# Cross-attention and a mixture of experts on one core: the bias of the second batch moves from a matmul to VectorE, and the scores are turned in one product

**Trace summary.** One profiled execution on the slowest core, in us unless ns is written; L12 is line 12 of the kernel. 1 busy time (PEld: TensorE's weight loads), 2 busy tenths in 40 slices (PEclk: granted clock), 3 DMA queues, 4 the chain that ended last, 5 costly groups with the idle time before them and its releaser, 6 DMA issues.

```text
span 328.6 us, 6101 instructions
## 1 busy us (share of the span) xinstructions
PE 321.5 (98%) x2219; PEld 216.8 (66%) x2219; DVE 252.4 (77%) x398; ACT 213.8 (65%) x310; POOL 271.0 (82%) x183
## 2 busy tenths in 40 slices
PE   7899999999999999999999999999999999999996
PEld 6676665565748475656657484757594649888785
DVE  6989579989869796979687786969666366589475
ACT  2566587684949494856758495959443745587963
POOL 5749999998978996998788888879798799688673
PEclk9999999999999999999999999999999999999999
DMA  5370000101020111011010101110101106300531
GB/s 141 95 204 0 2 0 8 46 20 32 4 64 4 49 19 33 4 35 31 21 34 19 34 18 35 18 33 5 36 6 31 32 4 177 112 2 0 151 127 47
DMA packets 23730, 14.28 MB, mean 43 GB/s; under 512 B 13579, under 2 KB 18889, under 8 KB 23701
## 3 DMA queue, kind: packets, MB, share of 16 engines
q1 hardware_dynamic: 23405, 13.76, 16.0%
q10 hardware_dynamic: 296, 0.13, 0.1%
HBM read 13.15 MB, written 0.74 MB: 42 GB/s over the span
## 4 chain that ended last, share of the span: by engine, by line
PE 91%; DVE 3%; ACT 2%; issue 1%; DMA 1%; POOL 1%; DVEq 0%; ACTq 0%
PE xo L602 23%; PE sc L578 22%; PE sc L487 6%; PE sc L488 5%; PE sc L489 5%; PE mx L528 3%; PE xo L528 3%; PE sc L588 2%; PE mx L704 2%; PE xo L704 2%; PE sc L602 2%; PE mx L488 2%; PE mx L487 2%; PE mx L489 2%; PE mx L817 1%
## 5 line engine op out<-in xcount | busy, mean ns | idle before, releaser
L1567 POOL TENSOR_TENSOR psum_acc<-psum_acc,probs 111x1024 f32<-111x1024 f32 x40 | 98.6, 2466 | 5.0
L951 ACT ACTIVATE probs<-sc 111x1024 f32<-111x1024 f32 x94 | 93.6, 1027 | 11.8 <-PE sc L588 7.0
L578 PE MATMUL sc<-q_pair,k_pair 64*111 64x512 f32 x564 | 85.7, 408 | 0.1
L602 PE MATMUL xo<-probs,v_sb 111*64 111x512 f32 x360 | 80.6, 596 | 0.0
L1160 DVE TENSOR_REDUCE part_max<-mx 128x4 f32<-128x888 f32 x48 | 51.6, 1075 | 34.4 <-PE mx L528 34.2
L602 PEld LDWEIGHTS xo<-probs,v_sb 111*64 111x64 f32 x360 | 24.5, 137 | 44.1 <-issue 43.1
L578 PEld LDWEIGHTS sc<-q_pair,k_pair 64*111 64x111 f32 x564 | 42.3, 171 | 14.5 <-issue 3.9
L1567 POOL TENSOR_TENSOR psum_acc<-probs 111x1024 f32<-111x1024 f32 x16 | 38.4, 2399 | 16.1 <-ACT probs L951 16.0
L1160 DVE TENSOR_REDUCE part_max<-xo 128x4 f32<-128x888 f32 x45 | 48.7, 1082 | 0.8
L955 ACT COPY o_t<-xo 128x512 f32<-128x512 f32 x15 | 8.8, 586 | 54.4 <-PE xo L602 54.4
L1574 POOL TENSOR_TENSOR psum_acc<-psum_acc,normed 111x1024 f32<-111x1024 f32 x12 | 28.6, 2382 | 12.7 <-DVE normed L1182 12.7
(11 more groups left out here) (301 smaller groups left out, 647.2 us busy)
## 6 DMA issues: line engine op xcount, KB each, us to landing
spread<-score_rows SPq DMA_DIRECT2D x16, 256.0 KB, 5.0
recips<-recip_rows SPq DMA_DIRECT2D x30, 128.0 KB, 2.9
w_raw<-in_L_ffn_W SPq DMA_DIRECT2D x8, 128.0 KB, 2.2
wv_raw<-in_L_xattn_Wkv SPq DMA_DIRECT2D x4, 128.0 KB, 2.7
wout_sb<-in_L_xattn_Wout SPq DMA_DIRECT2D x1, 512.0 KB
wqk_raw<-in_L_xattn_Wq SPq DMA_DIRECT2D x7, 64.0 KB, 1.9
wqk_raw<-in_L_xattn_Wkv SPq DMA_DIRECT2D x7, 64.0 KB, 2.1
x_tok<-in_x SPq DMA_DIRECT2D x2, 128.0 KB, 2.5
```

What stands on the lines that cost most here:

```text
L578: mm = pe.matmul(tile_ps(s, kt)[0:KP, h, :], k_pair[r, s % QKB, k_part, at], q_pair[r, s % QKB, q_part, :], start=(fresh and k_part + q_pa ...
L602: mm = pe.matmul(out_ps(s)[h * HD:(h + 1) * HD, :], v_sb[0:KP, s // 2 % 2, kt, at:at + HD], probs[0:KP, e % RING, h, :], start=(kt == 0), ...
L951: act.activation(probs[0:KP, e % RING, :, :], tile_ps(s, kt)[0:KP, :, :], ACT.Exp).then_inc(exp_done, 1)
L1567: pool.tensor_tensor(psum_acc[0:KP, s % 2, :, :], first, probs[0:KP, e % RING, :, :], ALU.add) \
```

**Timings so far.**

- time, median of 3 runs: 330.28 us (330.13 to 330.38)
- the profiled execution: 330.34 us, span 328.6 us
- TensorE matmul busy: 321.5 us, 98% of the span
- VectorE busy: 252.4 us, 77%
- ScalarE busy: 213.8 us, 65%
- GpSimd busy: 271.0 us, 82%
- chain that ended last: TensorE 91%, VectorE 3%, ScalarE 2%

**Task.**

```python
x = x + attention(context, layernorm(x))            # x is (2, 512, 128)
n = layernorm(x)
probs = softmax(n @ Wg)                              # (2, 512, 8)
scores = top2(probs) / sum(top2(probs))              # zero for the six other experts
h = relu(n @ W1[e] + b1[e])                          # per expert e, 256 wide
y = h @ W2[e] + b2[e]
out = x + sum over e of y * scores[..., e]
```

**Change tried.**

- The biases b2 of batch 1 were one matmul of the turned scores with b2 (`bias_term`), which ScalarE copied into the running sum (`copy_bias`). Both are gone. For experts 0 to 4 of batch 1 the bias is now added inside the multiplication by the scores, as batch 0 has it. For experts 5 to 7 twelve VectorE operations (`add_bias`, 3 experts by 4 tiles of 128 rows) add b2 times the score directly to x1's rows, from a copy of b2 spread over the partitions that three transfers bring in.
- The first expert of batch 1 is written to the running sum in one operation.
- `score` lies expert-major, so that one transpose of 32 columns gives what four of 8 columns gave, and ScalarE's copy is 32x128 in place of 8x512.
- The transfers of the spread scores of batch 1 go in the order 0, 1, 5, 2, 6, 3, 7, 4.

```diff
+SPREAD_ORDER = (0, 1, 5, 2, 6, 3, 7, 4)
-        b2_sb = sb("b2_sb", [E, D])
+        bias_rows = w1_raw[:, :, :].rearrange("p a c -> p (a c)")[:, 0:(B * E - SCALED) * D] \
+            .rearrange("p (e d) -> p e d", d=D)
-        score = sb("score", [P, B, QT, E])
-        score_t = psum_acc[0:E, 0, 0:B, 0:N]
+        score = sb("score", [P, B, E, QT])
+        score_t = psum_acc[0:QT * E, 0, 0:B, 0:P]
...
-            sp.dma_start(b2_sb[:, :], b2).then_inc(tail_loaded, 16)
...
             spread_recips(STEPS - 2)
+            sp.wait_ge(w1_split, E)
+            for e in range(SCALED - E, E):
+                sp.dma_start(bias_rows[:, e - (SCALED - E), :], b2[e].partition_broadcast(P)) \
+                  .then_inc(bias_loaded, 16)
...
-                for e in range(E):
+                for e in (SPREAD_ORDER if b else range(E)):
...
             def turn_scores(b):
                 pe.wait_ge(score_ready, b + 1)
-                for t in range(QT):
-                    mm = pe.transpose(score_ps[b][0:E, t * P:(t + 1) * P], score[:, b, t, :], ident[:, :])
-                mm.then_inc(score_turned, 1)
-
-            def bias_term():
-                pe.wait_ge(score_copied, 2)
-                pe.matmul(o_ps, b2_sb[:, :], score_t[:, 1, :], start=True, stop=True).then_inc(bias_ready, 1)
+                pe.transpose(score_ps[b][0:QT * E, 0:P], score[:, b].rearrange("p e t -> p (e t)"), ident[:, :]) \
+                  .then_inc(score_turned, 1)
...
-                if g == 11:
-                    bias_term()
...
-                act.copy(score_t[:, b, :], score_ps[b][0:E, :]).then_inc(score_copied, 1)
-
-            def copy_bias(b):
-                act.wait_ge(bias_ready, 1)
-                act.copy(acc_t(b), o_ps).then_inc(bias_copied, 1)
+                act.copy(score_t[:, b, :], score_ps[b][0:QT * E, 0:P]).then_inc(score_copied, 1)
...
-                if g == 0:
+                if e == 0:
+                    if b:
+                        dve.wait_ge(acc_v, g)
                     dve.scalar_tensor_tensor(acc_t(b), y, b2_col(e), spread[:, e, :], ALU.add, ALU.mult) \
                        .then_inc(acc_v, 1)
                     return
-                if b == 0:
-                    dve.scalar_tensor_tensor(y, y, b2_col(e), spread[:, e, :], ALU.add, ALU.mult) \
-                       .then_inc(y_scaled, 1)
-                else:
-                    dve.tensor_tensor(y, y, spread[:, e, :], ALU.mult).then_inc(y_scaled, 1)
-                dve.wait_ge(y_scaled, g)
-                if g == E:
-                    dve.wait_ge(bias_copied, 1)
+                dve.scalar_tensor_tensor(y, y, b2_col(e), spread[:, e, :], ALU.add, ALU.mult) \
+                   .then_inc(y_scaled, 1)
+                dve.wait_ge(y_scaled, g - b)
...
+            def add_bias(e):
+
+                n = e - (SCALED - E)
+                dve.wait_ge(x1_ready, 2)
+                dve.wait_ge(score_ready, 2)
+                dve.wait_ge(bias_loaded, 16 * (E - (SCALED - E)))
+                if n:
+                    dve.wait_ge(bias_added, n)
+                for t in range(QT):
+                    ins = dve.scalar_tensor_tensor(acc[:, 1, t, :], bias_rows[:, n, :], score[:, 1, e, t:t + 1],
+                                                   acc[:, 1, t, :], ALU.mult, ALU.add)
+                ins.then_inc(bias_added, 1)
...
+                if g == E + LAG:
+                    for e in range(SCALED - E, E):
+                        add_bias(e)
                 if LAG <= g < SCALED - 1:
                     add_expert(g - LAG)
```

More of the change, by code:

```diff
@@ L304, in xattn_moe @@
         score_copied = sem("score_copied")
-        bias_ready = sem("bias_ready")
-        bias_copied = sem("bias_copied")
+        bias_loaded = sem("bias_loaded")
+        bias_added = sem("bias_added")
         hid_ready = sem("hid_ready")
@@ L469, in _ @@
                     sp.wait_ge(added, adds(STEPS))
-                sp.dma_start(score_rows[b], score_t[:, b, :]).then_inc(rows_out, 16)
+                sp.dma_start(score_rows[b].rearrange("e (t p) -> (e t) p", p=P), score_t[:, b, :]) \
+                  .then_inc(rows_out, 16)
                 sp.wait_ge(rows_out, 16 * (b + 1))
-                for e in range(E):
+                for e in (SPREAD_ORDER if b else range(E)):
                     if b:
@@ L731, in _ @@
                 else:
-                    pe.wait_ge(tail_loaded, 16 * 4)
+                    pe.wait_ge(tail_loaded, 16 * 3)
                     pe.wait_ge(max_done, (s + 2) * UNITS - 1)
@@ L854, in turn_acc @@
                 if not b:
-                    pe.wait_ge(bias_copied, 1)
+                    pe.wait_ge(score_copied, B)
                 for t in range(QT):
@@ L1017, in w2_high @@
             def w2_high(e):
-                act.wait_ge(tail_loaded, 16 * 4)
+                act.wait_ge(tail_loaded, 16 * 3)
                 act.wait_ge(k_lo_done, 2 * (STEPS - WB + e // 2 + 1))
@@ L1110, in _ @@
                     copy_sum(STEPS - 1)
-                if g == 11:
-                    copy_bias(1)
                 if g == 7:
@@ L1350, in gate_end @@
                 chained(dve.reciprocal(g_trec[:, b, :], g_tsum[:, b, :]))
-                dve.tensor_tensor(score[:, b], top, g_trec[:, b, :].unsqueeze(2).to_broadcast([P, QT, E]), ALU.mult) \
+                dve.tensor_tensor(score[:, b].rearrange("p e t -> p t e"), top, g_trec[:, b, :].unsqueeze(2).to_broadcast([P, QT, E]), ALU.mult) \
                    .then_inc(score_ready, 1)
@@ L1382, in add_expert @@
                     return
-                if b == 0:
-                    dve.scalar_tensor_tensor(y, y, b2_col(e), spread[:, e, :], ALU.add, ALU.mult) \
-                       .then_inc(y_scaled, 1)
-                else:
-                    dve.tensor_tensor(y, y, spread[:, e, :], ALU.mult).then_inc(y_scaled, 1)
-                dve.wait_ge(y_scaled, g)
-                if g == E:
-                    dve.wait_ge(bias_copied, 1)
+                dve.scalar_tensor_tensor(y, y, b2_col(e), spread[:, e, :], ALU.add, ALU.mult) \
+                   .then_inc(y_scaled, 1)
+                dve.wait_ge(y_scaled, g - b)
                 dve.wait_ge(acc_v, g)
                 dve.tensor_tensor(acc_t(b), y, acc_t(b), ALU.add).then_inc(acc_v, 1)
+            def add_bias(e):
[9 more added lines that the diff above has]
+                ins.then_inc(bias_added, 1)
             def add_rows(b, bank, tiles, count):
                 dve.wait_ge(acc_turned, count)
+                if b:
+                    dve.wait_ge(bias_added, B * E - SCALED)
                 to = acc[:, b, tiles, :]
```

**Estimate beforehand.** TensorE's almost gapless chain from 303 us to the end was taken as the bound. Savings of 1.05 + 0.33 + 0.33 = 1.7 us were expected to arrive whole, giving 328.6 us, range 328.1 to 329.3 us.

**Effect.** Run time went up by 0.97%.

The kernel became slower: 333.63 us in the median of four runs (332.85 to 333.91) against 330.33 us (330.13 to 330.79) before, a ratio of 1.0097 with a 95% interval of 1.0085 to 1.011. The profiled execution took 332.85 us and its span is 331.1 us, 2.5 us more than the span before. In the rows from here on, a line number is that of the kernel of the run.

The account below looks back on a forecast made before the run.

Parts of the forecast that it names:

- the twelve multiply-adds: In VectorE's 4.31 us idle wait for the spread scores: twelve 128x128 operations take about 3.4 us and fit nearly whole.
- the 1.7 us that leave TensorE: TensorE's chain from 303 us: bias product and its passes save 1.05 us, two score turnings 0.33 us each.
- the new order of the transfers: Expert 5's scores third, not sixth, nearly 3 us sooner: VectorE starts scaling near 312 us and moves ahead of TensorE.
- a tail bound by VectorE's last operations: At the kernel's end: if VectorE's last four operations still bind, 0.3 to 0.7 us is given back.
- The rival: Twelve VectorE operations run long or wait for loads beyond 309 us, beside GpSimd's traffic: 331.2 us; chance of slower 0.03.

**Why the prediction was wrong.**

The forecast was 328.6 us; measured were 333.63 us.

**Main cause of the outcome.** Each of the twelve new VectorE operations reads two tensors from SBUF (the bias row and x1's rows), and while GpSimd works, such an operation gets through only once per GpSimd instruction. The twelve took 9.80 us, six of them 1.31 us each beside six GpSimd instructions and six 0.31 us each after these. With GpSimd held still they took 3.67 us; with the running sum of their products kept in PSUM, and GpSimd at work, they took 3.6 us and the kernel 328.42 us; with the twelve left out the kernel took 328.31 us. The rest of the change, taken together, costs nothing: without the twelve the kernel is 2.2 us faster than before. The Trainium skill, "SBUF — State Buffer", section "SBUF: two separate sides", calls this an exclusive lock on a pair of ports that VectorE and GpSimd share: between a VectorE operation with two SBUF inputs and a GpSimd operation that reads SBUF, the one that starts first holds the pair for its whole instruction and the other is blocked. The trace agrees for VectorE's side, since its operations end once per 1.31 us, about the spacing of GpSimd's instructions (1.30 us). That GpSimd is blocked for a whole VectorE operation it does not show: beside operations that take 0.31 us alone its instructions grew by 0.06 us.

**The step that failed: that the twelve multiply-adds take about 3.4 us and fit in the 4.31 us that VectorE idles.** They took 9.80 us. The size was read from four operations of 128x128 that took 1.12 us. Those read one SBUF tensor, and GpSimd was idle at that moment, waiting for their result, so they could not show a conflict. The work itself was sized well (3.67 us alone). What was missed is who else ran in the gap: GpSimd was busy with low parts from 306 to 311 us before the change. The gap of VectorE was a gap of VectorE only.

**How 9.8 us became 3.3 us.** Of the 9.8 us, 4.3 us filled the old idle time. The rest held back the first sum of batch 1, for which TensorE waited 3.31 us; after that it stood 1.68 us behind the kernel before. The scaling of the hidden values began 2.45 us later than before the change, ScalarE and GpSimd followed, and TensorE waited once more, 0.36 us, for a low part of GpSimd. With this the end lies 2.5 us later, which is what the profiled run lost. The other three runs of the changed kernel were 0.8 to 1.1 us longer still, and no trace of them was taken.

**Right: the 1.7 us that leave TensorE arrive at the end if nothing holds them.** With the running sum in PSUM, so that the operations did not wait, the kernel ran at 328.42 us against 330.49 us, 2.07 us less. The term was a little small: the transpose is 0.11 us in the chain of that kernel, as assumed, but with the bias product goes also the slow restart behind it, a product of 0.43 us in the chain before the change where its neighbours have 0.23 us. With these 0.20 us the sum is 1.9 us.

**Right in direction, wrong in path and too small in size: the new order of the transfers.** The forecast said that the tail would not follow TensorE without the new order, because VectorE's last low part was done only 0.34 us before TensorE read it, and named 0.3 to 0.7 us as what a tail bound by VectorE's last operations would give back. With the running sum in PSUM and the old order the kernel took 330.29 us, against 328.42 us with the new one: 1.9 us. What TensorE waited for there (0.37 us) was a low part of GpSimd, at the end of the path from the scaling on VectorE through ScalarE; VectorE's last low part was in time. Before the change this low part of GpSimd was done 0.26 us before TensorE read it, so it had the smaller slack of the two. The new order without the rest of the change was not run, so how much it is worth alone stays open.

**The rival.** The way to the slower side was named with its cause, operations that run long beside GpSimd's traffic, at 331.2 us and with 3 chances in 100. It happened, and cost 2.4 us more than that. The chance was too low for what the trace of the kernel before already held. Its attention part has VectorE add two SBUF tensors (`probs`), in these rows of VectorE and GpSimd:

```profile
63.74 3.38 DVE L1182 TENSOR_TENSOR normed<-probs 111x1024 f32<-111x1024 f32 x1
...
94.94 1.21 DVE L1182 TENSOR_TENSOR normed<-probs 111x1024 f32<-111x1024 f32 x1
```

```profile
60.35 5.68 POOL L1567 TENSOR_TENSOR psum_acc<-psum_acc,probs 111x1024 f32<-111x1024 f32 x2
...
96.23 2.39 POOL L1574 TENSOR_TENSOR psum_acc<-psum_acc,normed 111x1024 f32<-111x1024 f32 x1 [2.30 <-DVE normed L1182]
```

The second addition, with GpSimd idle, took 1.21 us. The first, of the same size, took 3.38 us and ended 1.09 us after the GpSimd instruction that was under way when it began (66.03).

**What to carry to other kernels.**

Before work is moved into an engine's idle time, look at what its neighbour does in that time, and take the price from rows with the same kind of operands under the same neighbour. Where a VectorE operation must run beside GpSimd, let one of its two tensors lie in PSUM (3.6 us for twelve here, against 9.8), or make the operations fewer and wider, since the wait is paid by the instruction (5.27 us for three of 128x512; these computed another sum and show the price alone). Such rows can stand far from the place of the change, as the additions of `probs` did. And when an unbroken run of one engine leads to the end, order the transfers by what starts that run.

**What the runs showed of the hardware.**

- The wait runs both ways but not evenly. Beside twelve short operations GpSimd's instructions grew from 1.29 to about 1.35 us; beside three of four times the length, to about 1.75 us. The Trainium skill, "GPSIMD Engine Reference", section "1. Specifications", lists GpSimd's SBUF interfaces as shared with VectorE, with contention for VectorE instructions with two SBUF inputs; here the measured cost to GpSimd was 0.06 and 0.46 us an instruction.
- A VectorE operation that reads one tensor from SBUF and one from PSUM and writes to SBUF did not wait: 0.69 us for 128x512 beside a busy GpSimd.
- Transfers did not slow the operations: with 253 GB/s coming in and GpSimd idle they took 0.31 us each.
- The three runs of the changed kernel that took 333.6 to 333.9 us had a mean granted clock of 0.995, the profiled one of 332.85 us had 1.0. The changed kernel has a TensorE gap of 3.31 us that the kernel before has not. Whether the clock fell behind that gap was not seen in a trace and stays open.
